# Convolution kernel: products in four 32-column tiles, inverse in one pass, squares gathered on GpSimd

**Profiler page.** The page is one execution under the profiler, slowest core; times in us unless marked ns, Lnnn a source line. Parts: engine busy times, 40 slices in busy tenths (PEclk is TensorE's granted clock), DMA queues, the critical chain, the costliest instruction groups (busy, mean ns, idle before and its releaser), DMA issues. The chain is left out here.

```text
span 5625.8 us, 129292 instructions
## 1 busy us (share of the span) xinstructions
PE 4815.2 (86%) x46030; PEld 3661.4 (65%) x46030; DVE 4628.4 (82%) x6465; ACT 3873.1 (69%) x11442; POOL 2478.3 (44%) x1776
## 2 busy tenths in 40 slices
PE   5799899889899898898899899958888888888886
PEld 2566566566666665665666666647878787777876
DVE  3688878788888788788888878868899888988898
ACT  3677777677777777776777777746666667666764
POOL 3333333333333333333333333346666666666663
PEclk7899999999999999999999999979999999999998
DMA  4688788788788887788888888576777767777775
GB/s 133 108 157 154 145 147 155 139 152 146 146 149 150 149 153 146 145 153 145 152 146 149 151 147 155 102 132 159 168 169 172 166 164 169 169 168 172 165 172 134
DMA packets 1278144, 851.00 MB, mean 151 GB/s; under 512 B 1207839, under 2 KB 1208729, under 8 KB 1276848
## 3 DMA queue, kind: packets, MB, share of 16 engines
q1 hardware_dynamic: 1277456, 841.77, 75.2%
HBM read 517.98 MB, written 320.95 MB: 149 GB/s over the span
## 5 line engine op out<-in xcount | busy, mean ns | idle before, releaser
L467 POOL TENSOR_TENSOR c_toep<-c_toep,c_minus 56x2352 f32<-56x2352 f32 x192 | 790.2, 4116 | 2275.6 <-DMA c_toep<-khat 2275.6
L588 ACT ACTIVATE c_xhat<-c_pa 64x252 f32<-64x252 f32 (+1 forms) x3456 | 1387.9, 402 | 574.6 <-PE c_pa L490 544.4
L520 PE MATMUL c_pd<-c_prodT,c_inv 128*112 128x448 f32 x3072 | 1384.9, 574 | 134.4 <-DVE c_prodT L707 134.4
L603 ACT ACTIVATE c_prod<-c_pb,c_scale_of 128x224 f32<-128x224 f32 (+1 forms) x2304 | 889.9, 446 | 393.5 <-PE c_pb L507 378.5
L490 PE MATMUL c_pa<-c_fwd,s_x 114*64 114x168 f32 x12288 | 1117.5, 313 | 29.0 <-DMA s_x<-c_below 26.2
L507 PEld LDWEIGHTS c_pb<-c_toep,c_xhat 120*64 120x64 f32 x16128 | 856.1, 138 | 415.1 <-issue 398.2
L507 PE MATMUL c_pb<-c_toep,c_xhat 120*64 120x112 f32 x16128 | 1003.8, 263 | 142.3 <-ACT c_xhat L588 107.7
L1047 PE MATMUL t_psum<-t_weights,t_xT 112*96 112x140 f32 x7168 | 1039.5, 289 | 1.2 <-ACT t_vfeat L1175 1.0
L490 PEld LDWEIGHTS c_pa<-c_fwd,s_x 114*64 114x64 f32 x12288 | 821.7, 138 | 301.8 <-issue 273.6
L1047 PEld LDWEIGHTS t_psum<-t_weights,t_xT 112*96 112x96 f32 x7168 | 894.9, 168 | 7.0 <-issue 1.6
L520 PEld LDWEIGHTS c_pd<-c_prodT,c_inv 128*112 128x112 f32 x3072 | 492.5, 180 | 609.8 <-issue 554.3
(11 more groups left out here) (138 smaller groups left out, 5039.8 us busy)
## 6 DMA issues: line engine op xcount, KB each, us to landing
c_toep<-khat SPq DMA_DIRECT2D x192, 882.0 KB
s_x<-in_x SPq DMA_DIRECT2D x192, 784.0 KB, 6.0
x<-s_x SPq DMA_DIRECT2D x192, 784.0 KB, 11.1
t_x<-x SPq DMA_DIRECT2D x128, 672.0 KB, 5.6
out<-t_x SPq DMA_DIRECT2D x128, 672.0 KB, 4.6
t_x<-x SPq DMA_DIRECT2D x128, 504.0 KB, 4.5
out<-t_x SPq DMA_DIRECT2D x128, 504.0 KB, 4.4
c_toep<-khat SPq DMA_DIRECT2D x192, 147.0 KB
```

Of the source, the lines that this page charges most:

```text
L467: nc.gpsimd.tensor_tensor(lower[:, :, :, 0], upper[:, :, :, 1], minus[0:W].rearrange("p (u v) -> p u v", u=1).broadcast_to([W, U, W]), ALU ...
L520: mm = pe.matmul(pd[0:KP, k % 2, 0:VP // 2 * HB], inv[:, 2 * vh + r, :], prodT[:, VP // 2 * part:VP // 2 * part + VP // 2, vh + r, :], sta ...
L588: ins = nc.scalar.activation(dst, src, ACT.Copy)
L603: ins = nc.scalar.activation(dst, src, ACT.Copy, scale=scale_of[:, s:s + 1])
```

**Timings so far.**

| | before |
|---|---|
| time, median of 3 (lowest, highest) | 5625.3 us (5616.08, 5630.4) |
| profiled execution, its own time | 5627.6 us |
| profiled execution, span | 5625.8 us |
| TensorE (PE) matmuls busy | 4815.2 us, 86% |
| VectorE (DVE) busy | 4628.4 us, 82% |
| ScalarE (ACT) busy | 3873.1 us, 69% |
| GpSimd (POOL) busy | 2478.3 us, 44% |
| DMA packets, share of 16 engines | 75.2% |

**Computes.**

```python
x = x + conv(gn(x))     # gn: 32 groups of 6 channels, per image
x = x + attention(gn(x))

def conv(x):            # one 55x55 filter per channel, made by a small sine network
    k = sine_net(z) * (exp(-distance * abs(deltas)) + shift)
    y = irfft2(rfft2(x, s) * rfft2(k, s), s)[..., 27:27 + 56, 27:27 + 56]
    return y + bias * x
```

**Modification.** Products: the 42 frequencies are split into four quarters (11, 11, 10 and 10) in place of two halves. A matmul has 32 images as weights in place of 64, and writes one of four 32-partition strips of PSUM; the two short quarters repeat their last frequency, so that a step has 88 matmuls in place of 42. There is a unit B for each image half and each of three runs of frequencies, six as before, and one copy by ScalarE in place of two empties it. Inverse: the 32 places of a quarter hold both waves of its frequencies, so one pass over 128 partitions replaces two accumulated ones; each unit D has one matmul for each image half, which writes 64 of the 128 partitions. The second image half therefore begins at partition 64 of x, and the partitions between are cleared once. Transposes: four of 32 x 28 elements in place of two of 42 x 32. `prod` has a buffer for each image half in place of one for each of two channels. Squares: GpSimd adds the squares of a group's six channels (`gather`), and VectorE reduces them once in a group. VectorE takes its share of the forward copies in two units in place of three. Loads and stores of a channel are two DMAs in place of one. The orders change as listed.

```diff
-A_UNITS = [3, 3, 3, 3, 2, 2]
-B_UNITS = [4, 4, 4, 3, 3, 3]
-DVE_A = (0, 1, 2)
+A_UNITS = [3, 3, 3, 3, 2, 2]
+B_UNITS = [4, 4, 3]
+DVE_A = (0, 1)
...
-PE_STEP = "B0 A0 B1 D0 A1 B2 D1 A2 B3 A3 D2 B4 A4 B5 A5 D3".split()
+PE_STEP = "B0 A0 A1 B1 A2 B2 D0 A3 D1 A4 B3 D2 A5 B4 D3 B5".split()
...
-ACT_STEP = "B0 A0 Q0 B1 A1 B2 A2 B3 A3 B4 A4 B5 A5".split()
+ACT_STEP = "B0 A0 A1 B1 A2 B2 A3 Q0 A4 B3 A5 B4 B5".split()
...
-DVE_STEP = "T0 A0 T1 D0 A1 N0 D1 A2 R0 N1 S0 D2 N2 D3".split()
+DVE_STEP = "H0 H1 A0 A1 R0 N0 D0 G0 D1 N1 S0 D2 N2 D3 G1".split()
...
-        prod = sb("prod", [128, 2, VP, PITCH])
-        prodT = sb("prodT", [128, VP, PITCH // 32, 32])
+        prod = sb("prod", [128, 2, W, QUARTER])
+        prodT = sb("prodT", [128, 2, W, HB])
...
+                def gather(it, n):
+
+                    if not live(it, n) or n % CG == 0:
+                        return
+                    if live(it, n + 3):
+                        pool.wait_ge(toep_made, 2 * (it * CI + n + 4))
+                    pool.wait_ge(squared, it * CI + n + 1)
+                    nc.gpsimd.tensor_tensor(energy[:], energy[:], square[:], ALU.add).then_inc(gathered, 1)
...
-                    for r in range(B_UNITS[k]):
-                        for half in range(2):
-                            u = UH * half + sum(B_UNITS[:k]) + r
-                            mm = pe.matmul(pb[HALF * half:HALF * half + B, k % PB_BANKS, 2 * W * r:2 * W * r + 2 * W],
-                                           xhat[0:KT, par, u, :], toep[0:KT, at, u].rearrange("p v r -> p (v r)"),
+                    p, t = divmod(k, len(B_UNITS))
+                    for r in range(B_UNITS[t]):
+                        for q in range(4):
+                            u = U_FROM[q] + min(sum(B_UNITS[:t]) + r, U_PER[q] - 1)
+                            mm = pe.matmul(pb[QUARTER * q:QUARTER * q + HB, k % PB_BANKS, 2 * W * r:2 * W * r + 2 * W],
+                                           xhat[0:KT, par, u, HB * p:HB * p + HB], toep[0:KT, at, u].rearrange("p v r -> p (v r)"),
                                            start=True, stop=True)
...
-                    for r in range(2):
-                        mm = pe.matmul(pd[0:KP, k % 2, 0:VP // 2 * HB], inv[:, 2 * vh + r, :],
-                                       prodT[:, VP // 2 * part:VP // 2 * part + VP // 2, vh + r, :],
-                                       start=(r == 0), stop=(r == 1))
+                    for p in range(2):
+                        mm = pe.matmul(pd[HALF * p:HALF * p + HALF, k % 2, 0:VD * HB], inv[:],
+                                       prodT[:, p, VD * k:VD * k + VD, :], start=True, stop=True)
...
-                        wait(act, turned, (it * CI + n - 1) * 2)
+                    if t == 0:
+                        wait(act, turned, (it * CI + n - 1) * 4 + 2 * p + 2)
...
-                    wait(act, sq_summed, it * CI + n)
+                    group, c = it * 2 + n // CG, n % CG
+                    if c == 0:
+                        wait(act, sq_summed, group)
+                    else:
+                        wait(act, gathered, group * (CG - 1) + c - 1)
                     act.wait_ge(d_add, (it * CI + n + 1) * ND)
-                    nc.scalar.activation(square[:], image(slice(0, KP), n), ACT.Square).then_inc(squared, 1)
+                    nc.scalar.activation((square if c else energy)[:], image(slice(0, KP), n), ACT.Square).then_inc(squared, 1)
...
-                def turn(it, n, part):
+                def turn(it, n, p, half):
                     if not live(it, n):
                         return
-                    if part == 0:
-                        dve.wait_ge(b_out, (it * CI + n + 1) * NBU)
-                    wait(dve, d_mm, (it * CI + n - 1) * ND + 2 * part + 2)
-                    rows = slice(VP // 2 * part, VP // 2 * part + VP // 2)
+                    dve.wait_ge(b_out, (it * CI + n) * NBU + len(B_UNITS) * (p + 1))
+                    wait(dve, d_mm, (it * CI + n - 1) * ND + 2 * half + 2)
+                    rows = slice(W // 2 * half, W // 2 * half + W // 2)
...
-                    if not live(it, n):
+                    if not live(it, n) or n % CG < CG - 1:
                         return
-                    dve.wait_ge(squared, it * CI + n + 1)
-                    nc.vector.reduce_sum(rs[:, n % CI, 1, :], square[:], AX.X).then_inc(sq_summed, 1)
+                    dve.wait_ge(gathered, (it * 2 + n // CG + 1) * (CG - 1))
+                    nc.vector.reduce_sum(rs[:, n % CI, 1, :], energy[:], AX.X).then_inc(sq_summed, 1)
...
-                        if kind == "T":
-                            turn(it, n - 1, int(k))
+                        if kind == "H":
+                            turn(it, n - 1, 1, int(k))
+                        if kind == "G":
+                            turn(it, n, 0, int(k))
```

More of the change, by code:

```diff
@@ L30 @@
 HALF = 64
-KP = 2 * H
+KP = HALF + H
 KT = HALF + W
@@ L64, in constants @@
     fwd = np.zeros((KX, 2, 2, U), np.float64)
-    inv = np.zeros((2, 2, 32, 2, 2, KP), np.float64)
-    mask = np.zeros((KP, 2, 2), np.float64)
+    inv = np.zeros((4, QUARTER, HALF), np.float64)
+    mask = np.zeros((KP, 2, 4), np.float64)
     mean = np.zeros((KP, KP), np.float64)
     weight = np.where(u == 0, 1.0, 2.0) / L
+    for q in range(4):
+        for r, wave in enumerate((np.cos(th), -np.sin(th))):
+            for a in range(U_PER[q]):
+                u2 = U_FROM[q] + a
+                inv[q, UQ * r + a, 0:H] = wave[:, u2] * weight[u2]
     for p in range(2):
-        rows = slice(H * p, H * p + H)
+        rows = slice(HALF * p, HALF * p + H)
         fwd[rows, 0, p] = np.cos(th)
@@ L73, in constants @@
         fwd[KP + p, :, p] = fwd[rows, :, p].sum(axis=0)
[L74 to L78, removed]
-                    for half in range(2):
-                        u2 = UH * half + v
-                        inv[half, p, place, vh, block - vh, rows] = wave[:, u2] * weight[u2]
+        mask[HALF * p, p] = 1.0
         mean[rows, rows] = 1.0 / (2 * H)
@@ L87, in constants @@
     return {
-        "k_fwd": f(fwd.reshape(KX, 4 * U)), "k_inv": f(inv.reshape(128, 4 * KP)), "k_mean": f(mean),
-        "k_mask": f(mask.reshape(KP, 4)),
+        "k_fwd": f(fwd.reshape(KX, 4 * U)), "k_inv": f(inv.reshape(128, HALF)), "k_mean": f(mean),
+        "k_mask": f(mask.reshape(KP, 8)),
         "k_gmean": f(np.kron(np.eye(HC // CG), np.full((CG, CG), 1.0 / (CG * H * W)))),
@@ L119, in filters @@
     assert NCH * CJ == JH and 2 * FORD == 128 and NB * JB == KH
-    x, stats, x_in, st = (shared[n] for n in ("x", "stats", "x_in", "st"))
+    x, stats, x_in, spare_clear, st = (shared[n] for n in ("x", "stats", "x_in", "spare_clear", "st"))
     with ExitStack() as ctx:
@@ L253, in _ @@
                 pool.wait_ge(w3_clear, 1)
+                for s in range(2):
+                    pool.memset(x[32:64, s], 0.0).then_inc(spare_clear, 1)
+                pool.wait_ge(spare_clear, 2)
                 pool.wait_ge(loaded, LOADS)
@@ L334, in convolution @@
         scale = sb("scale", [KP, HB])
-        chosen = sb("chosen", [KP, 4, HB])
-        scale_of = sb("scale_of", [128, 2])
+        chosen = sb("chosen", [KP, 8, HB])
+        scale_of = sb("scale_of", [128, 2, 2])
         below = sb("below", [KP, HB, W])
@@ L350, in convolution @@
         below_made, below_in = sem("below_made"), sem("below_in")
-        summed, squared, sq_summed = sem("summed"), sem("squared"), sem("sq_summed")
-        stored = [sem("stored0"), sem("stored1")]
+        summed, squared, gathered, sq_summed = sem("summed"), sem("squared"), sem("gathered"), sem("sq_summed")
+        stored = [[sem(f"stored{p}{r}") for r in range(2)] for p in range(2)]
         sums_out = [sem("sums_out0"), sem("sums_out1")]
@@ L367, in image, with run @@
             return x[rows, s, c, 0:HB * W].rearrange("p (b w) -> p b w", w=W)
-        def run(eng, step):
-            for n in range(CI if IT > 1 else CI + 2):
+        def run(eng, step, lag=2):
+            for n in range(CI if IT > 1 else CI + lag):
                 step(0, n)
@@ L377, in run @@
             if IT > 1:
-                for n in range(CI + 2):
+                for n in range(CI + lag):
                     step(IT - 1, n)
@@ L421, in step @@
                         load_toep((n + 2) % NT, channel + 2)
+                    os, oc = divmod((n - 2) % CI, CG)
                     if live(it, n - 2):
-                        os, oc = divmod((n - 2) % CI, CG)
                         sp.wait_ge(d_add, (it * CI + n - 1) * ND)
-                        sp.dma_start(x1[channel - 2].rearrange("p h b w -> (p h) (b w)"), x[0:KP, os, oc, 0:HB * W])\
-                            .then_inc(stored[n % 2], 16)
+                        for p in range(2):
+                            sp.dma_start(x1[channel - 2, p].rearrange("h b w -> h (b w)"),
+                                         x[HALF * p:HALF * p + H, os, oc, 0:HB * W]).then_inc(stored[p][n % 2], 16)
```

(60 more changed lines are left out.)

67 lines of the change are left out of this document (37 added, 30 removed).

**Outcome.** New time over old: 1.0149, so slower.

| | before | changed |
|---|---|---|
| time, median (lowest, highest) | 5621.65 us (5616.08, 5630.4) | 5709.34 us (5686.37, 5719.01) |
| ratio, 95% interval | | 1.0149 (1.0114 to 1.0183) |
| profiled execution, span | 5625.8 us | 5712.8 us |
| TensorE matmuls busy | 4815.2 us, 86% | 4509.3 us, 79% |
| VectorE busy | 4628.4 us, 82% | 4261.9 us, 75% |

A forecast was written before the change was run, and what follows sets the result against it. TensorE was taken to bound the convolution, 16.6 of an 18.4 us step. Of 3.4 us saved on the inverse, about 2.1 was credited: a step of 16.3, 400 us over 192 steps, 5225 us; range 5070 to 5430 us.

The forecast's parts named there:

- TensorE's work: Per step: inverse from 7.2 to 3.8 us, products unchanged at 5.3 us, so TensorE needs 13.2 us, before 16.6.
- strips run side by side: Inverse: one pass in two overlapping strips, 16 records two at a time, 3.8 us a step, 3.4 saved.
- VectorE and ScalarE: Per step: VectorE falls from 15.2 to 13.6 us through fewer copies and reductions; ScalarE stays near 13.3 us.
- TensorE bounds the convolution: Kernel before, stretch read: TensorE's matmuls are busy 902.54 of 1000 us, 16.6 us of an 18.4 us step.
- TensorE then needs 13.2 us and DMA 14.9: Convolution step after the change: engines lie close together, so about 2.1 of 3.4 us is gained, a step of 16.3.
- at half the moving columns … I estimate 30 ns: Products: 176 records at 30 ns, judged from the attention's 27 ns records, make 5.3 us a step, no change.
- The way to slower that I named: Products: 176 records keeping 62 ns cost 10.9 us against 5.2, time about 6065 us; chance of slower overall 0.09.

**Why the prediction was wrong.**

Forecast were 5225 us, a gain of 400; measured were 5709.34 us, a loss of 1.5%. The main cause is the DMA work of a step: a queue in which each image load waits for an image store kept the loads at least 17.6 us apart, and with half of the filter blocks' bytes left out the changed kernel took 316 us less. That it became slower, and not only no faster, is due to late instructions: TensorE ran dry in the middle of a unit.

- **TensorE's work: right in kind, a little off in size.** Forecast: inverse from 7.2 to 3.8 us a step, products unchanged at 5.3, 13.2 us in all. Measured: 4.0 and 6.0 us, and 15.1 us in all, of which 2.6 us ran at the lower of the clock's two levels, so by estimate about 13.8 at full clock. The granted clock fell from 0.98 to 0.91 between 2000 and 3000 us: after 4.42 us without a matmul, 24 forward records took 3.36 us, and 1.93 us a step later. With two strips of products in place of four and no wait for the means, steps that nothing held were 13.7 us long. That strips run side by side had been read from a mean duration above the busy time per record; the inverse before, which has no strips, shows that too (871 records of 575 ns in 393.5 us), so the row did not show it. The measured 4.0 us do.
- **VectorE and ScalarE: right on the mean.** 13.4 us for 13.6 forecast, and 13.8 for 13.3. But the mean hides something that "TensorE bounds the convolution" leaves out. Over 144 channels of the kernel before, in the three steps of each group of six that gather the next group's statistics, VectorE was busy 17.4 of 18.1, 18.0 of 18.3 and 17.9 of 19.1 us, and 12.5 us in each of the others; in the changed kernel it is 17.1, 16.1 and 15.1 us, and some 10.6. In those steps VectorE leaves less to gain than TensorE. A mean step of 16.3 us was still possible with these numbers, so this is not what failed.
- **The step that failed: "TensorE then needs 13.2 us and DMA 14.9", and so a step of 16.3 us.** I took the DMA's busy share times the step as its floor, as if the DMA engines could be kept busy throughout. Here they were not: they need 16.0 us of the 19.0 us step (14.9 forecast), since the load of a new image waits until the store out of the same place has landed, and the next filter blocks are issued behind that load, in one queue. This cycle has a length that the busy share does not show. In the changed kernel image loads are never less than 17.6 us apart (between 400 and 3400 us), 18.6 in the median, and the queue waits 226 us of 1000 for its stores, where it waited 2.3 us before. Of the 2.7 us by which a step of 19.0 us exceeds the forecast, the shortest cycle explains 1.3; late instructions were worth some 0.45 (86 us over 192 steps), and the rest is not told apart.
- **The main cause of the outcome is therefore the DMA work of a step**: with TensorE's work cut, the queue's cycle holds the kernel at about the step length that it had. Shown by leaving out half of the filter blocks' bytes, 0.5 of 2.7 MB but 5.8 of 16.0 us of the DMA engines' time a step: the changed kernel falls to 5392.97 us, 316 us less. The same cut in the kernel before shortened none of five classes of its steps by more than 0.4 us; its time rose to 5787.29 us, since in the sixth small VectorE operations came to meet GpSimd's. No other edit gave back more than 93 us: with two strips of products in place of four and the rows of means copied without a wait, so that late instructions were all but gone, the kernel took 5616.84 us, and its queue waited 303.8 us of 1000 for stores. Half of the filter bytes do not bring the forecast step either: it is 17.1 us, not 16.3, with VectorE busy 17.1 of 18.4 and 15.0 of 15.5 us in two of the three steps with statistics.
- **What made it slower, and not only no faster: "at half the moving columns … I estimate 30 ns" a product record.** The busy time was nearly right (34 ns), but 256 pairs of instructions a step in place of 164 come over the same DMA engines, among whose packets the trace counts the instruction queue's, and they come late. With four strips of products as its only change the kernel before became 270 us slower (5890.27 us), with 206 us of stops that no semaphore explains; two strips in place of four in the changed kernel, which leaves out half of the products, gave back 86 us, to 5622.97 us, level with the kernel before. I priced an instruction by the engine's time alone and never asked what its delivery costs. With half of the filter bytes left out the same number of instructions came nearly in time (stops of 25 us in place of 140 over 144 channels), so both causes draw on the same DMA engines, and the 316 us hold a part of both.
- The Trainium skill's page "Runtime: NRT & Kernel Launch", section "Instruction fetch mechanics", calls the crossing of a block of instructions "mostly hidden". The trace agrees for the kernel before, which has no such stop, and not for the changed one; there the measurement decides.
- **The way to slower that I named** (62 ns a product record) did not occur: 312.4 us for 9266 records are 34 ns each.
- **Left open:** why the cycle grew from 16.0 to 17.6 us at its shortest. The DMA engines' own time for nearly the same bytes grew with it, from 14.9 to 16.0 us a step. Splitting loads and stores in two cost 22 us in the kernel before; the order of the queue's issues and the two DMAs for the sums were not tried alone. A run that lets the load come a step later, so that the queue never waits, was not made.

**What to carry to other kernels.**

Before crediting a cut on one engine, follow the DMA queue through a step: if a load waits for a store in the same queue to land, that chain from load to load has a length of its own, and busy share times step does not give it. Weigh a transfer by the time of its packets and not by its bytes: here 39% of the bytes were 60% of the time. Look at each kind of step by itself, since a mean over six steps hid three in which VectorE was nearly full. Count the instructions too: when tiles are made smaller at equal busy time, ask whether a loop body with over half as many instructions again can be fetched by DMA engines that are already four fifths busy. And when several waits appear after a change, take DMA work away before moving units in a list: the moved units gave back 30 to 41 us, the half of the filter bytes 316.

**What the runs showed that I had not expected.**

A VectorE operation on two SBUF inputs stood still for as long as a GpSimd instruction ran. In the kernel before with half of the filter bytes left out, operations on 32 elements met GpSimd's work on the filter blocks (timeline):

```profile
2088.02 4.10 POOL L468 TENSOR_TENSOR c_toep<-c_toep,c_minus 56x2352 f32<-56x2352 f32 x1 [11.90 <-DMA c_toep<-khat]
...
2089.17 3.02 DVE L648 TENSOR_TENSOR c_q<-s_stats 112x32 f32<-112x32 f32 x1
...
2092.07 2.24 POOL L471 COPY c_toep<-c_toep 56x2352 f32<-56x2352 f32 x1
2092.11 2.26 DVE L649 TENSOR_TENSOR c_part<-s_stats 112x32 f32<-112x32 f32 x1
...
2094.30 0.20 DVE L650 TENSOR_TENSOR c_part<-s_stats 112x32 f32<-112x32 f32 x1
...
2095.21 0.63 PE L531 MATMUL c_pm<-c_q,s_mean 112*112 112x64 f32 x2 [6.54 <-DVE c_q L655]
```

The first ends with GpSimd's product, the second with its copy; alone they take 0.2 us, as the third does, and TensorE waits 6.54 us for the chain. In the kernel before the second of these operations took 203 to 210 ns every time; here the median of the first is 3.25 us and of the second 2.26 us. The half load changed the time at which GpSimd begins and so made them meet, which is why that kernel became slower with less to do. The Trainium skill's page "SBUF — State Buffer", section "Who interferes with whom", states it: a VectorE instruction with two SBUF inputs contends with a GpSimd instruction that reads SBUF, over a port pair that the page calls an exclusive lock. The traces agree, with 3.02 and 2.26 us for 0.20.
